# Spreading the first cross-attention maxima over the last three head pairs of the self-attention

## The diff under test

Three head pairs instead of two alternate by batch at the end, so there are 12 such steps (k = 0 to 11), and weights of two pairs are kept beside the loop's. Steps 6 to 11 hold 2, 2, 3, 3, 2 and 2 units, all in banks 2 and 3, which the transposed probabilities use too. Three norms lie in steps 3 to 11. `pair_finish` is gone: the last step's transposes, values and output projection lie in the first cross group, the fourth norm in the second and third, and the fourth batch's query transposes in the third and fourth; these four groups are written out. Units are 14 ahead instead of 17. In the last batch the statistics of the third norm are spread over two groups. Queries of the first batch are loaded as soon as each half is stored.

```diff
-AHEAD = 17
+AHEAD = 14
+STEP_UNITS = {6: 2, 7: 2, 8: 3, 9: 3, 10: 2, 11: 2}
-        LAST = HP * B - 2 * B
+        LAST = HP * B - 3 * B
...
-            return KB if w in (1, 3) else 2 * (w % 2)
+            return 2 if w < AHEAD else 2 * (w % 2)
... VectorE
             def pair_step(st):
                 n, k, par = st.n, st.k, st.par
+                units = STEP_UNITS.get(k, 0)
                 maxima(n, par, 0)
                 if st.prior:
                     copy_prT(n - 1)
                 maxima(n, par, 1)
                 inverse_sums(n, par, 0)
+                if units == 3:
+                    next_unit()
                 if st.more:
                     copy_k(n + 1, 1 - par)
+                if k in (4, 7, 10):
+                    rows2((k - 4) // 3)
+                if units:
+                    next_unit()
                 inverse_sums(n, par, 1)
...
                 if st.more:
                     copy_v(n + 1, 1 - par)
+                    if units:
+                        next_unit()
...
+                if units and not st.more:
+                    next_unit()
+                if k in (3, 6, 9):
+                    stats2(k // 3 - 1)
...
+            def first_group():
+                n = HP * B - 1
+                next_unit()
+                copy_prT(n)
+                for i in range(2):
+                    next_unit()
+                for i in range(2):
+                    add_y(n, B - 1, i, 7, again=True)
+                for i in range(6):
+                    next_unit()
+                cross_add(0, 0, 0)
+
+            first_group()
+            cross_group(1, 0, 1, at={2: [lambda: stats2(3)]})
+            cross_group(2, 0, 2, at={3: [lambda: rows2(3)]})
+            cross_group(3, 0, 3)
... the last batch
+            at = {0: {2: [lambda: moments3(0)], 5: [lambda: moments3(1)]},
+                  1: {3: [lambda: moments3(2), lambda: ln_variances(dve, 2, 0, NT - QT)]},
+                  2: {units_left(2) - 1: [lambda: ln_rows(dve, 2, 0, NT - QT, 2 * B + 1)]}}
... TensorE
                 scores(n, st.par, st.prior)
                 if st.prior:
+                    if units_begun[0]:
+                        pe.wait_ge(nmax_ready, units_begun[0])
                     turn_probs(n - 1, 1 - st.par)
...
+                if units == 3:
+                    pe.wait_ge(prT_ready, n)
+                    next_unit()
                 if st.more:
-                    project_k(st.next_b, n + 1, w)
+                    project_k(st.next_b, n + 1, w_next)
...
                     attend(n - 1, 1 - st.par)
+                if units:
+                    next_unit()
                 if st.more:
...
-                    project_v(st.next_b, n + 1, w)
+                    project_v(st.next_b, n + 1, w_next)
+                    if units:
+                        next_unit()
...
+            def first_group():
+                n = HP * B - 1
                 for i in range(7):
+                    if i == 0:
+                        pe.wait_ge(exp_done, 2 * QT * (n + 1))
+                    if i == 0:
+                        next_unit()
+                    cross_exp_scores(0, 0, 2 * i + 2)
...
+                    if i == 1:
+                        pe.wait_ge(nmax_ready, AHEAD)
+                        turn_probs(n, n % 2)
+                    if i == 3:
+                        pe.wait_ge(xqT_ready, 3 * DC)
+                        attend(n, n % 2, 7)
+                        next_unit()
...
+                    if i == 5:
+                        pe.wait_ge(nmax_ready, 16)
+                        turn_max(1, 1, bank=3)
+                        project_out(n, 0, False, wo_last[:, 1], (7, 7))
```

More of the change, by code:

```diff
@@ L48 @@
 EPS = 1e-5
-ROOTS_AT, EXP_AT = 10, 15
-AHEAD = 17
+ROOTS_AT, EXP_AT = 1, 15
+AHEAD = 14
+STEP_UNITS = {6: 2, 7: 2, 8: 3, 9: 3, 10: 2, 11: 2}
+assert sum(STEP_UNITS.values()) == AHEAD
 UNITS = 8 * B * NG
@@ L104, in decoder_layer @@
         wo = view(D)
-        wqkv_last = view(DC, 3, P)
-        wo_last = view(D)
+        wqkv_last = view(2, DC, 3, P)
+        wo_last = view(2, D)
         qq = view(2, S)
@@ L305, in pair_steps @@
             pair(0, first=True)
-            with eng.Fori(1, HP - 2) as hp:
+            with eng.Fori(1, HP - 3) as hp:
                 pair(hp)
-            for k in range(2 * B):
-                step(Step(LAST + k, k // 2, (k - 1) // 2 % B, (k + 1) // 2, more=k < 2 * B - 1, k=k))
+            for k in range(3 * B):
+                step(Step(LAST + k, k // 3, (k - 1) // 3 % B, (k + 1) // 3, more=k < 3 * B - 1, k=k))
             finish()
@@ L345, in _ @@
             sp.dma_start(cs[:, :, :], c_in).then_inc(c_loaded, 16)
-            for c in range(DC):
-                sp.dma_start(wqkv_last[:, c, :, :], wqkv_in[c, :, :, HP - 1, :]).then_inc(last_loaded, 16)
-            sp.dma_start(wo_last[:, :], wo_in[HP - 1]).then_inc(last_loaded, 16)
+            for i in range(2):
+                for c in range(DC):
+                    sp.dma_start(wqkv_last[:, i, c, :, :], wqkv_in[c, :, :, HP - 2 + i, :]).then_inc(last_loaded, 16)
+                sp.dma_start(wo_last[:, i, :], wo_in[HP - 2 + i]).then_inc(last_loaded, 16)
             def store_parts(scr, ready, k0, ms):
@@ L405, in _ @@
                 load_keys(0, g)
-            with sp.Fori(3, HP - 1) as hp:
+            with sp.Fori(3, HP - 2) as hp:
                 load_wqkv(hp)
                 load_wo(hp)
[L411 to L416, removed]
+            for c in range(DC):
+                store_parts(scr_q, parts_ready, B * DC, range(c, c + 1))
+                sp.wait_ge(parts_stored[c], 48 * (B * DC // PARTS + 1))
+                for g in range(c * NG // DC, (c + 1) * NG // DC):
+                    load_queries(0, g)
+            store_parts(scr_q, parts_ready, B * DC, range(DC, 2 * DC))
             def load_max(n, g):
@@ L427, in _, with load_behind @@
             load_max(0, 0)
-            store_parts(scr_q, parts_ready, B * DC, range(3 * DC, B * DC))
-            wait_stored(2 * B * DC)
-            with sp.Fori(0, B - 1) as b:
+            store_parts(scr_q, parts_ready, B * DC, range(2 * DC, 3 * DC))
+            wait_stored(B * DC + 3 * DC)
+            def load_behind(b):
                 for g in range(NG):
@@ L438, in _ @@
                     load_w13(2 * b + g // 2, g % 2)
+            load_behind(0)
+            store_parts(scr_q, parts_ready, B * DC, range(3 * DC, B * DC))
+            wait_stored(2 * B * DC)
+            with sp.Fori(1, B - 1) as b:
+                load_behind(b)
             for g in range(NG - 1):
@@ L581, in _ @@
                 split_context(n)
-            with pool.Fori(2, HP - 2) as hp:
+            with pool.Fori(2, HP - 3) as hp:
                 for b in range(B):
                     normalise(hp * B + b, b)
-            for k in range(2 * B):
-                if k in (4, 6):
-                    split_queries(k - 4)
+            for k in range(3 * B):
+                if k in (5, 8, 11):
+                    split_queries((k - 5) // 3 * DC)
                 normalise(LAST + k, k)
-                if k in (4, 6):
-                    split_queries(k - 3)
-            for m in range(2 * DC, B * DC):
+                if k in (5, 8, 11):
+                    split_queries((k - 5) // 3 * DC + 1)
+            for m in range(3 * DC, B * DC):
                 split_queries(m)
@@ L690, in pair_step @@
                     copy_ctxT(DC * st.b)
-                if k in (4, 6):
-                    copy_xqT(k - 3, OUT_T)
+                if k in (5, 8):
+                    copy_xqT((k - 5) // 3 * DC + 1, OUT_T)
+                if k == 10:
+                    copy_mT(0)
+                if st.prior and not st.more:
+                    copy_oT(n - 1)
                 exp_scores(n, st.par, 1)
-                if st.prior:
+                if st.prior and st.more:
                     copy_oT(n - 1)
@@ L699, in pair_step @@
                     copy_vs(n + 1, 1 - st.par)
-                if k in (2, 4, 6):
-                    b = k // 2 - 1
+                if k in (3, 6, 9):
+                    b = k // 3 - 1
                     ln_scalar(act, QT * b, QT * (b + 1), B + b + 1)
[L703 to L714, removed]
+                if k in (4, 7, 10):
+                    copy_xqT((k - 4) // 3 * DC, OUT_T)
+                if k == 11:
+                    copy_xqT(3 * DC - 1, VB)
+            pair_steps(act, pair_step, lambda: None)
             def exp_logits(k, t0, t1):
@@ L728, in _, with cross_group @@
             exponentials(0, 0)
-            def cross_group(n, more, at=None):
+            def cross_group(n, more, at={}, own_max=True):
                 for u in range(1, 16):
-                    if at and u == at[0]:
-                        at[1]()
                     exponentials(n, u)
-                    if u == 9 and more:
+                    for then in at.get(u, ()):
+                        then()
```

(163 more changed lines are left out.)

81 lines of the change are left out of this document (30 added, 51 removed).

## The computation

```python
x = x + attn(layernorm(x), w_qkv, w_out)     # 16 heads of 64, causal, window of 64 keys
x = x + xattn(layernorm(x), ctx, ctx)        # 16 heads of 16, softmax over all 512 context rows
x = x + ffn(layernorm(x), ...)               # router, 8 experts, top 2, and a shared expert

# xattn, for each of 4 batches and 16 heads:
scores = einsum('bqnd,bknd->bnqk', qh, kh) * scale
probs = softmax(scores, axis=-1)
out = einsum('bnqk,bknd->bqnd', probs, vh)
```

## The kernel as it stood

| what | value |
| --- | --- |
| time, median of 3 | 960.52 us (960.44 to 960.73) |
| the profiled execution | 962.84 us, span 961.1 us |
| TensorE busy | 903.2 us, 94% |
| VectorE busy | 528.5 us, 55% |
| ScalarE busy | 426.5 us, 44% |
| chain that ended last | TensorE 82%, VectorE 5%, issue 3%, GpSimd 3%, ScalarE 3%, DMA 2% |
| one plain pair step, in the chain | 10.29 us (the same row at 290.69 and at 300.98 us) |
| statistics of a norm of one batch on VectorE, at 350.53 us | 1.41 + 0.38 + 0.17 us |
| its normalised rows, at 358.20 us | 2.14 us |

### One profiled run, no edit

One profiled execution on the slowest core, in us unless ns is written; L12 is line 12 of the kernel. 1 busy time (PEld: TensorE's weight loads), 2 busy tenths in 40 slices (PEclk: granted clock), 3 DMA queues, 4 the chain that ended last, 5 costly groups with the idle time before them and its releaser, 6 DMA issues.

```text
span 961.1 us, 17062 instructions
## 1 busy us (share of the span) xinstructions
PE 903.2 (94%) x5790; PEld 522.9 (54%) x5791; DVE 528.5 (55%) x935; ACT 426.5 (44%) x1113; POOL 205.3 (21%) x249
## 2 busy tenths in 40 slices
PE   5999999999999976999999998899999999999997
PEld 3667767776776753233222321555556666666664
DVE  6656676666667778678778776362222222222225
ACT  3745455445446651577777777331112222222210
POOL 2645412112211542200000000007501111111120
PEclk9999999999999997699999999899999999999999
DMA  7931120000000131144333322152311111111107
GB/s 220 218 82 40 56 82 5 16 5 16 6 22 1 56 77 34 39 105 111 99 89 87 109 57 105 49 176 95 95 39 44 44 44 44 44 44 44 44 23 267
DMA packets 71448, 68.05 MB, mean 71 GB/s; under 512 B 15986, under 2 KB 62482, under 8 KB 71410
## 3 DMA queue, kind: packets, MB, share of 16 engines
q1 hardware_dynamic: 68002, 58.20, 22.3%
q0 software_dynamic: 3408, 9.34, 2.7%
HBM read 44.48 MB, written 22.88 MB: 70 GB/s over the span
## 4 chain that ended last, share of the span: by engine, by line
PE 82%; DVE 5%; issue 3%; POOL 3%; ACT 3%; DMA 2%; SPq 0%; POOLq 0%; ACTq 0%; DVEq 0%
PE ps L1445 15%; PE ps L1459 7%; PE ps L1209 7%; PE ps L1216 7%; PE ps L1116 6%; PE ps L1191 6%; PE ps L1100 6%; PE ps L1107 5%; PE ps L1169 5%; PE ps L1157 3%; POOL xsort L620 3%; PE ps L1135 3%; PE ps L1144 3%; PE ps L1383 2%; PE ps L1451 2%
## 5 line engine op out<-in xcount | busy, mean ns | idle before, releaser
L842 DVE TENSOR_REDUCE xnm<-ps 128x2 f32<-128x1024 f32 x128 | 151.1, 1220 | 41.8 <-PE ps L1191 41.1
L726 ACT ACTIVATE region_b<-ps 128x512 f32<-128x512 f32 x256 | 145.1, 594 | 54.3 <-PE ps L1209 50.1
L1445 PE MATMUL ps<-region_a,xn 128*128 x312 | 143.9, 604 | 0.1
L648 ACT ACTIVATE region_a<-ps,nmax 128x128 f32<-128x128 f32 x256 | 90.5, 366 | 68.6 <-DVE nmax L809 68.4
L548 POOL TENSOR_TENSOR region_a<-region_a,rinv 128x512 f32<-128x512 f32 x64 | 66.5, 1040 | 213.9 <-DVE rinv L815 213.9
L1209 PE MATMUL ps<-region_b 98*128 98x512 bf16 x256 | 93.1, 393 | 12.2 <-ACT region_b L726 10.5
L1034 DVE TENSOR_TENSOR region_b<-region_b,ps 128x512 f32<-128x512 f32 x39 | 26.8, 688 | 137.8 <-ACT region_b L775 137.8
L1445 PEld LDWEIGHTS ps<-region_a,xn 128*128 128x128 f32 x312 | 56.3, 190 | 61.1 <-issue 57.9
L1191 PE MATMUL ps<-region_b 96*128 96x512 bf16 x256 | 81.4, 403 | 6.1 <-DVE xnm L842 6.0
L775 ACT ACTIVATE region_b<-ps 128x512 f32<-128x512 f32 x39 | 23.3, 597 | 136.1 <-PE ps L1445 136.1
L626 POOL DMA_INDIRECT ydst<-xn,dest x39 | 37.7, 965 | 207.7 <-ACT xn L781 207.7
(11 more groups left out here) (138 smaller groups left out, 1228.8 us busy)
## 6 DMA issues: line engine op xcount, KB each, us to landing
region_a<-in_L_ffn_w_dram SPq DMA_DIRECT2D x16, 512.0 KB, 3.5
region_b<-scr_k SPq DMA_DIRECT2D x96, 64.0 KB, 2.4
xsort<-zrow SPq DMA_DIRECT2D x1, 4992.0 KB, 23.2
xn<-xsort SPq DMA_DIRECT2D x39, 128.0 KB, 2.1
region_b<-in_L_ffn_w_dram SPq DMA_DIRECT2D x8, 512.0 KB, 8.0
region_a<-ydst SPq DMA_DIRECT2D x8, 512.0 KB, 8.3
region_a<-in_L_attn_w_qkv_dram SPq DMA_DIRECT2D x16, 192.0 KB, 2.8
scr_k<-region_a SPq DMA_DIRECT2D x24, 128.0 KB
```

The costliest lines, as they stand in the source:

```text
L648: nc.scalar.activation(pr[:, b % 2, h, t, :], ps[:, SCORES + h, t * P:(t + 1) * P], ACT.Exp, bias=nmax[:, b % 2, j:j + 1], accum_out=rsum[ ...
L726: nc.scalar.activation(ex[:, k % 2, h, :], ps[:, 4 + u % 2, :], ACT.Exp).then_inc(ex_ready, 1)
L842: nc.vector.tensor_reduce(xnm[:, par, h, 2 * q2:2 * q2 + 2], ps[:, bank:bank + 2, :], AXX, ALU.max, negate=True).then_inc(nmax_ready, 1)
L1445: mm = nc.tensor.matmul(ps[:, bank, :], xgT[:, par, c, :], we[:, c, :], start=(c == 0), stop=(c == DC - 1))
```

## Expected

TensorE was taken to bound the kernel up to about 350 us, then a serial chain of softmax, norms and 17 units. Sum: 960.5 - 24 + 5 - 3 + 3, about 941; less early low clock, 939.5 us, range 931 to 950.

## Measured

The kernel now needs 1.6% less time.

The changed kernel takes 947.28 us (median of 4, 943.69 to 949.46) against 960.62 us beside it: ratio 0.9837, 95% interval 0.9809 to 0.9865. Repeated later, unedited, it took 950.41 us against 963.12 us: ratio 0.9849, 0.9817 to 0.988. It is 12.7 to 13.3 us faster, and its own times spread over some 6 us; those of before spread over 0.5 us in the first comparison and over 6.9 us in the second (961.16 to 968.03).

What follows compares the result with a forecast made beforehand.

Steps and rivals of the forecast that it cites:

- The transition as the target: From 350 to 400 us, 15.7 us of TensorE idle and some 8.5 us lost to half clock: 24 us to attack.
- 5 us of new stalls: In the six steps that take the 14 units: VectorE about full, one pair of banks shared, some 5 us added.
- 3 us of banks and waits: Near 400 us: bank and wait time outside the 24 us comes back, as much as the 2 to 3 us added.
- 1.5 us of early low clock: At 360 to 380 us, granted clock 0.84: this also goes, taking the forecast from about 941 to 939.5 us.
- The rival: In the steps, reductions in TensorE's path return 17 us, halved clock over ten more: about 966 us; chance of slower 0.06.
- the term for the groups behind the first: Next two cross groups carry the fourth norm, last batch three more units: 2 to 3 us added for both.
- The 21 us that I counted free on VectorE: In six steps of 10.3 us: 21 us free on VectorE; units need 17 us, two norms of about 4 us the rest.

## Looking back

### Why the prediction was right in its direction and range, and too high in its gain

The kernel became 13.3 us faster (947.28 against 960.62 us; 12.7 us in a second comparison). Forecast were 939.5 us, 21 us faster, with a range of 931 to 950 us.

**Main cause.** The 14 maximum units used to stand with little beside them, behind the last pair step; now they lie under the matmuls of six steps. With these units put back behind the last step, and the transpose of the first maxima with them, the kernel took 960.28 us, against 950.41 us for the changed kernel on the same chip: 9.9 of the 12.7 us won there are lost. VectorE was then busy 9.93 us of 10 in the stretch, and TensorE's clock fell to 0.50. With the last step's rest (transposes, values, projection) alone taken out of the first cross group and put ahead of it, the kernel took 957.28 us in the median, 6.9 us more; its executions fall into two sets, five of them 0.0 to 4.7 us slower and five 9.1 to 11.3 us slower at a lower mean clock. From the scores of step 20, where the changed steps begin, to the end of the first cross group the change won 25.1 us; the units put back cost 11.2 us of them and the rest put back 8.2 us. No run takes the remaining 5.7 us apart: the fourth norm and three units left this stretch too, and a third pair alternates by batch.

**What was right.**

- The transition as the target. I said 24 us of idle time and half clock between 350 and 400 us were all on the path; less 5 us of new stalls, and with 3 us of banks and waits and 1.5 us of early low clock added, some 23.5 us were to be won there. From step 20 to the first cross group's end the trace shows 176.4 us before and 151.3 us after, 25.1 us won, with a granted clock of 1.00 up to 400 us, where it had been 0.50 from 380 to 400. The sum agrees; the 3 us and the 1.5 us were measured by no run.
- The rival, with every reduction in TensorE's path and the clock halved behind it (966 us), is what the kernel with the units put back behind the last step shows in part (960.28 us). Under the steps it did not happen.

**Where it was wrong.** The step that failed was the term for the groups behind the first: "I put 2 to 3 us on both" the fourth norm in the next two groups and the three units left for the last batch. The second to the fourteenth of the sixteen cross groups gave back 7.6 us in the profiled execution and 9.6 us in a second one. The parts, against 13.45 us for a group before:

- The second group: 15.0 us, 1.5 us longer. The fourth norm's statistics (1.41 + 0.38 + 0.17 us before) stand there in a row of VectorE's reductions. The chain of the changed kernel:

```profile
378.72 6.79 DVE xnm L864 x6
...
390.41 1.32 DVE stats L264 x4
...
392.34 1.14 DVE xnm L864
393.52 0.60 PE ps L1239 x2
```

  TensorE's unit at 393.52 waits 0.96 us for a reduction that stands behind nine others, the first group's sums and the norm's statistics. The six reductions in a row at 378.72 come of the last step's late projection, but they are not the reason: with the last step's rest put ahead of the first group only four stood there, and the second group still took 15.0 us. What both have in common is the norm's statistics and 14 units ahead instead of 17; no run took either out of this group.

- The third group: 16.1 us, and 17.7 us in the second trace. I priced the norm on VectorE and left out ScalarE. The fourth norm's square root now stands between exponentials, and two table loads of 1.28 us keep TensorE waiting 2.63 us. With the root replaced by a copy, which loads no table in its trace, the group took 14.0 us and the kernel 943.76 us instead of 950.41 us; 3.7 of these 6.7 us lie in the group. The page "ScalarE: Activation LUTs" of the Trainium skill (What ACT_TABLE_LOAD costs) gives about 1.28 us for the load and adds a drain of about 1.38 us to every switch; the load agrees, but the trace shows no such drain: from the start of the first load (398.28 us) to the first exponential behind the second (401.10 us) it is 2.82 us. The trace of before had this price already, in the cross group of the last batch that holds the third norm's root: 16.2 us instead of 13.45, with table loads at 591.14 and 592.66 us and a granted clock of 0.50 behind them (596 to 598 us):

```profile
584.59 0.66 PE ps L1341 x4
...
600.81 0.66 PE ps L1341 x4
```

- The fourth and fifth groups: 14.1 and 13.9 us. A query transpose that takes 0.60 us moved into each of the third and the fourth group; the rest was not tried apart.

- The steady groups: 13.65 us. I counted the three units fewer as work for the last batch; but every group then runs 14 ahead. With three more units put into the fourth group the later ones were back at 13.45 us. In the slower group a unit waits 0.31 us for a reduction in its middle, a wait that the faster ones lack; that it is the end of a group's maxima falling there that costs the time is an argument that no run tests. Over some seven such groups that is 1.4 us.

- The first group of the last batch, with the third norm's moments spread into it: 14.3 us, while VectorE is busy 19.53 us of 20 (540 to 560 us). Not tried apart.

Another term erred the other way: the 5 us of new stalls under the steps were too many. Two units waited there for a reduction, 1.31 and 0.83 us, 2.1 us in all, in stretches where VectorE is at 9.08 us of 10. The 21 us that I counted free on VectorE were in any case fewer than the 25 us that I put there (17 us of reductions and two norms of about 4 us); but the six steps also grew by the units' own matmuls, 14 x 0.43 = 6.0 us, which I left out of that count.

The remaining 3.6 us between the fastest, profiled execution and the median are partly the clock's. One execution with the same waits had a half clock behind the table loads of the third group, and a longer one behind those of the last batch's root, and lost 1.6 and 1.1 us there against the fastest. I had taken the low clock to be gone with the transition. What else differs between executions (3.0 us before the changed steps, 1.9 us after the last group) is not explained here.

### What to carry to other kernels

Work that only needs an idle engine belongs under the stage that another engine fills, and a serial transition is worth more than its idle time when the matmuls behind it run at half clock: count both. Then price what moves into the next stage on every engine, not only on the one that does most of it: one square root of 0.21 us between exponentials cost 2.1 to 3.7 us here. And look for that price in the trace at hand: a root between exponentials stood in the kernel before, in a group of 16.2 us instead of 13.45. A number of units kept ahead is also a phase: 14 instead of 17 made every steady group 0.19 us longer here.

### What the runs showed of the hardware that was not expected

One gap of TensorE, the same 2.63 us behind the same two table loads, was followed by a granted clock of 1.00 in one execution (401.75 to 410 us) and, in another, by 1.00 for 1.2 us and then by 0.60 and 0.54 over the four us from 406 to 410 us. Of the five traces in which this root stands, the gap is 2.63 us in all: the clock stayed at 1.00 in two, where the group took 16.1 us, and went to half in three, where it took 17.7 us (the kernel repeated, and with the units behind the last step) and 19.2 us (with the last step's rest ahead of the first group). The page "TensorE: Matmul & The Clock Gate" of the Trainium skill (Part 1) says that a hardware block sets the clock by how busy TensorE has been recently, and that the number of matmuls at the low clock, there at a kernel's start, differs from run to run; these traces agree in that they differ behind the same gap, and no run shows what decides it. A gap of this size is thus a part of the spread of a kernel's times: here 1.6 us between two executions of the same kernel.
